# Window sums of three images on VectorE, values inside the attention's loop, and a new order of the tail

### Which function is being tuned?

```python
# t: tokens after the attention (layer 2); q = _ln_t(t)
dw = depthwise_conv(q, 9 taps); pw = grouped 1x1 conv of dw      # TensorE, "point"
ca = (pw + b) * q                                                # "gate"
kern = einsum('blhi,hki->blhk', ca, ak_w) + ak_b                 # "kernels"
w = softmax(kern, axis=-1)                                       # maxima, exponents, weights
v = q @ pt_w.T + pt_b                                            # "values"
win = vp[:, idx]                                                 # 9 shifted copies of v
out = einsum('blkhd,blhk->blhd', winh, w)                        # "slide" (weigh) and "sum"
t = t + out
t = t + _L2_ffn_ref(_ln_t(t), ...)   # needs maxima and minima over all tokens before it can start
```

### What does the change do?

Halves 0 to 5 (images 0 to 2, `ADDED = 3`) are summed by VectorE, with five additions in place, and TensorE sums the other ten halves. Eight halves are weighed within the attention's loop, where it was four; no sum by TensorE is in the loop any more. The values of seven images are made in the loop, where it was four. The list of the tail has a new order, and SyncE's stores and loads are put in another order: the feed-forward weights are loaded after the last store of values, not after the fourth.

```diff
-        VALUES_AT = (84, 87, 92, 98)
-        HALVES_AT, SUMS_AT = (92, 96, 101, 104), (97, 98, 103, 106)
+        VALUES_AT = (84, 86, 88, 90, 94, 98, 108)
+        ADDED = 3
+        HALVES_AT = (92, 93, 95, 97, 100, 102, 105, 109)
...
-        SLIDING = [("stats", 7), ("slide", 4), ("finish", 0), ("point", 6), ("norm", 7), ("values", 4), ("gate", 6), ("turn", 7), ("columns", 7), ("sum", 4),
-                   ("slide", 5), ("values", 5), ("finish", 1), ("sum", 5), ("slide", 6), ("range", 2), ("round", 2), ("sum", 6),
-                   ("values", 6), ("slide", 7), ("finish", 2), ("sum", 7), ("point", 7), ("slide", 8), ("gate", 7), ("values", 7),
-                   ("kernels", 3), ("sum", 8), ("slide", 9), ("maxima", 3), ("exponents", 3), ("sum", 9), ("weights", 3), ("range", 1),
...
+        SLIDING = [("stats", 7), ("norm", 7), ("point", 6), ("gate", 6), ("sum", 6), ("turn", 7), ("columns", 7), ("finish", 0),
+                   ("slide", 8), ("sum", 7), ("finish", 1), ("slide", 9), ("finish", 2), ("values", 7), ("sum", 8), ("final_norm", 0),
+                   ("range", 2), ("round", 2), ("final", 0), ("finish", 3), ("slide", 10), ("sum", 9), ("point", 7), ("gate", 7),
+                   ("kernels", 3), ("slide", 11), ("final_norm", 1), ("sum", 10), ("maxima", 3), ("exponents", 3), ("weights", 3),
+                   ("range", 1), ("final", 1), ("sum", 11), ("final_norm", 2), ("finish", 4), ("slide", 12), ("final", 2), ("slide", 13),
...
@@ load_windows
-                else:
-                    sp.wait_ge(sp_summed, half - 3)
+                elif half - 4 < 2 * ADDED:
+                    sp.wait_ge(sp_added, half - 3)
+                else:
+                    sp.wait_ge(sp_summed, half - 3 - 2 * ADDED)
+                sp.wait_ge(v_stored[b % 2], 16 * (b // 2 + 1))
@@ SyncE's order, the end of it
+            store_values(6)
+            load_windows(8)
+            load_windows(9)
+            load_columns(7)
+            store_values(7)
+            load_weights()
+            for half in range(10, 2 * NB):
                 load_windows(half)
@@ GpSimd, copy_columns
-                pool.wait_ge(ln2.rstd_ready, b + 1 if b < NB - 1 else ln2f.first + 1)
+                pool.wait_ge(ln2.rstd_ready, b + 1)
@@ TensorE, conv_values
+                pe.wait_ge(ln2.ut_ready, ln2.first + b + 3)
@@ VectorE, weigh_values
+                if b < ADDED:
+                    dve.wait_ge(sp_used, half + 1)
+                    step(vec.tensor_tensor(values[:, 0:4, :], values[:, 0:4, :], values[:, 4:8, :], ALU.add))
+                    step(vec.tensor_tensor(values[:, 0:2, :], values[:, 0:2, :], values[:, 2:4, :], ALU.add))
+                    vec.tensor_tensor(values[:, 0, :], values[:, 0, :], values[:, 1, :], ALU.add)
+                    dve.wait_ge(att.added, b + 1)
+                    step(vec.tensor_tensor(res[:, half, :], res[:, half, :], values[:, KW - 1, :], ALU.add))
+                    vec.tensor_tensor(res[:, half, :], res[:, half, :], values[:, 0, :], ALU.add).then_inc(sp_added, 1)
```

More of the change, by code:

```diff
@@ new lines, in conv_attn_hybrid_kernel @@
+        SLIDING = [("stats", 7), ("norm", 7), ("point", 6), ("gate", 6), ("sum", 6), ("turn", 7), ("columns", 7), ("finish", 0),
[3 more added lines that the diff above has]
+                   ("range", 1), ("final", 1), ("sum", 11), ("final_norm", 2), ("finish", 4), ("slide", 12), ("final", 2), ("slide", 13),
+                   ("sum", 12), ("finish", 5), ("final_norm", 3), ("final", 3), ("sum", 13), ("slide", 14), ("slide", 15), ("extremes", 0),
+                   ("extremes", 1), ("final_norm", 4), ("final", 4), ("sum", 14), ("finish", 6), ("extremes", 2), ("extremes", 3),
+                   ("final_norm", 5), ("final", 5), ("sum", 15), ("extremes", 4), ("quantise", 0), ("final_norm", 6), ("extremes", 5),
+                   ("finish", 7), ("final", 6), ("turned", 0), ("final_norm", 7), ("final", 7), ("extremes", 6), ("extremes", 7),
+                   ("copy", 0)]
@@ L418, in conv_attn_hybrid_kernel @@
             sem, ("sp_ones", "sp_conv", "sp_ca", "sp_vmm", "sp_vpad", "sp_kern", "sp_sub", "sp_exp", "sp_step"))
-        sp_used, v_ones = map(sem, ("sp_used", "v_ones"))
+        sp_used, sp_added, v_ones = map(sem, ("sp_used", "sp_added", "v_ones"))
         f_loaded, f_wmr, f_wmt, f_pow, f_powd, f_stat, f_turned, f_diag, f_statd, f_dc, f_csb = map(
@@ L728, in _ @@
             sp.wait_ge(v_padded, 16 * 2)
-            for b in range(NB):
+            for b in range(3):
                 store_values(b)
                 if b:
[L732 to L740, removed]
+                    load_windows(2 * b - 2)
+                    load_windows(2 * b - 1)
+            store_values(3)
+            load_windows(4)
+            load_columns(5)
+            store_values(4)
+            load_windows(5)
+            load_windows(6)
+            store_values(5)
+            load_windows(7)
+            load_columns(6)
+            store_values(6)
[5 more added lines that the diff above has]
+            for half in range(10, 2 * NB):
                 load_windows(half)
@@ L1281, in sum_window @@
                 bank = ps[:, 2 + b % 2, st * C:(st + 1) * C]
-                if b == 0:
+                if b == ADDED:
                     pe.wait_ge(att.p_ready, NB * NH)
-                after(pe, sp_first, b - 1)
+                after(pe, sp_first, b - 1 - ADDED)
                 for k in range(KW):
@@ L1289, in turn_weights @@
             def turn_weights(_):
-                pe.wait_ge(sp_first, NB)
+                pe.wait_ge(sp_first, NB - ADDED)
                 pe.wait_ge(att.o_copied, 3 * NB)
@@ L1310, in _ @@
                       lambda b, tt, h: v1[:, 2 * b + tt, h, :], prob_t, wproj, slot_loaded,
-                      hooks((TURN_AT, turn_norm), (POINT_AT, convolve), (KERN_AT, kernels), (VALUES_AT, conv_values),
-                            (SUMS_AT, sum_window)))
+                      hooks((TURN_AT, turn_norm), (POINT_AT, convolve), (KERN_AT, kernels), (VALUES_AT, conv_values)))
             def final_turn(b):
@@ L1748, in copy_sum @@
                     return
-                act.wait_ge(sp_summed, half + 1)
+                act.wait_ge(sp_summed, half + 1 - 2 * ADDED)
                 nc.scalar.activation(res[:, 2 * b:2 * b + 2, :], ps[:, 2 + b % 2, 0:2 * C].rearrange("p (t c) -> p t c", c=C),
@@ L1755, in _ @@
                       hooks((tuple(i + 1 for i in TURN_AT), copy_norm),
-                            (NORM_AT, norm_batch), (tuple(i + 1 for i in SUMS_AT), copy_sum),
+                            (NORM_AT, norm_batch),
                             (EXPONENTS_AT, kernel_exponents), (tuple(i + 1 for i in VALUES_AT), copy_values)))
@@ L2320, in weigh_values @@
                                   ALU.mult).then_inc(sp_used, 1)
+                if b < ADDED:
[6 more added lines that the diff above has]
+                    vec.tensor_tensor(res[:, half, :], res[:, half, :], values[:, 0, :], ALU.add).then_inc(sp_added, 1)
             def sum_statistics(b):
-                dve.wait_ge(sp_first, b + 1)
+                if b < ADDED:
+                    dve.wait_ge(sp_added, 2 * b + 2)
+                else:
+                    dve.wait_ge(sp_first, b + 1 - ADDED)
                 tiles = slice(2 * b, 2 * b + 2)
```

### What did one profiled run look like?

The page is one execution under the profiler, slowest core; times in us unless marked ns, Lnnn a source line. Parts: engine busy times, 40 slices in busy tenths (PEclk is TensorE's granted clock), DMA queues, the critical chain, the costliest instruction groups (busy, mean ns, idle before and its releaser), DMA issues.

```text
span 538.3 us, 8141 instructions; the slowest of 8 cores (521.5 to 538.3 us)
## 1 busy us (share of the span) xinstructions
PE 434.0 (81%) x2891; PEld 324.1 (60%) x2891; DVE 346.2 (64%) x815; ACT 225.1 (42%) x452; POOL 107.5 (20%) x156
## 2 busy tenths in 40 slices
PE   4369799989898797999998986989928373895997
PEld 3243346469675565666676966978813162453996
DVE  5899626656476475666655535679678887872432
ACT  3355532152145365465544111314257690661331
POOL 5210112411024020112111217006411151000100
PEclk9669869787769897999999997999967777866699
DMA  6400005644867816745134574855005301400000
GB/s 143 95 5 0 0 0 163 207 159 142 266 162 219 215 51 147 175 121 117 26 87 164 188 230 120 272 207 187 1 0 168 67 1 54 124 1 2 0 2 15
DMA packets 37924, 57.88 MB, mean 108 GB/s; under 512 B 7382, under 2 KB 33068, under 8 KB 36860
## 3 DMA queue, kind: packets, MB, share of 16 engines
q1 hardware_dynamic: 35884, 53.83, 35.1%
q10 hardware_dynamic: 2000, 3.54, 2.2%
HBM read 37.44 MB, written 12.44 MB: 93 GB/s over the span
## 4 chain that ended last, share of the span: by engine, by line
PE 54%; DVE 20%; SPq 8%; ACT 5%; DMA 5%; issue 4%; POOL 2%; ACTq 1%; DVEq 0%; POOLq 0%
PE ps L1286 9%; PE ps L1188 6%; PE ps L1203 4%; PE ps L1250 4%; PE ps L1521 3%; PE ps L991 3%; SPq L600 3%; PE ps L1511 3%; PE ps L978 3%; PE ps L1021 2%; PE ps L960 2%; DVE arena L2448 2%; PE ps L1273 2%; SPq L588 2%; SPq L612 2%
## 5 line engine op out<-in xcount | busy, mean ns | idle before, releaser
L1973 DVE TENSOR_REDUCE nmx<-ps 128x2 f32<-128x512 f32 x96 | 64.0, 682 | 41.5 <-PE ps L960 41.4
L1545 ACT ACTIVATE arena<-ps 128x512 f32<-128x512 f32 x96 | 55.6, 590 | 69.1 <-PE ps L978 68.7
L960 PE MATMUL ps<-k_slot,q_slot 112*128 112x256 f32 x192 | 47.4, 342 | 6.0 <-DMA q_slot<-scr_relw_low 3.4
L1286 PE MATMUL ps<-arena,ident 128*128 128x192 f32 x288 | 51.7, 336 | 0.0
L978 PE MATMUL ps<-q_slot,k_slot 114*128 114x256 f32 x192 | 45.6, 323 | 5.7 <-DMA q_slot<-nmx_rows 5.6
L1286 PEld LDWEIGHTS ps<-arena,ident 128*128 128x128 f32 x288 | 49.2, 198 | 0.0
L960 PEld LDWEIGHTS ps<-k_slot,q_slot 112*128 112x128 f32 x192 | 34.2, 220 | 15.7 <-issue 6.2
L978 PEld LDWEIGHTS ps<-q_slot,k_slot 114*128 114x128 f32 x192 | 31.7, 205 | 11.8 <-DMA q_slot<-nmx_rows 6.3
L2318 DVE TENSOR_TENSOR arena<-arena 128x1728 f32<-128x1728 f32 x16 | 30.9, 1950 | 11.1 <-DMA arena<-v_rows 11.1
L1188 PE MATMUL ps<-arena,wqkv 96*96 96x512 f32 x64 | 36.1, 725 | 2.1 <-ACT arena L1616 2.1
L991 PE MATMUL ps<-arena 128*17 128x256 f32 x384 | 26.6, 397 | 0.0
(11 more groups left out here) (346 smaller groups left out, 936.7 us busy)
## 6 DMA issues: line engine op xcount, KB each, us to landing
arena<-v_rows SPq DMA_DIRECT2D x16, 864.0 KB, 5.8
q_slot<-scr_q_top SPq DMA_DIRECT2D x12, 192.0 KB, 4.6
k_slot<-scr_k_top SPq DMA_DIRECT2D x12, 192.0 KB, 3.7
arena<-in_L_ffn_w_dram SPq DMA_DIRECT2D x1, 2304.0 KB, 10.5
q_slot<-arena SPq DMA_DIRECT2D x18, 96.0 KB, 2.7
arena<-arena SPq DMA_DIRECT2D x8, 197.9 KB, 5.0
arena<-arena SPq DMA_DIRECT2D x8, 197.8 KB, 5.6
arena<-arena SPq DMA_DIRECT2D x8, 197.6 KB, 6.6
```

The lines of the kernel that those rows point to most:

```text
L960: last = nc.tensor.matmul(ps[:, SCORE_BANKS[j % 3], st * S:(st + 1) * S], q[0:-2, st * P:(st + 1) * P], k[0:-2, :], start=True, stop=True)
L1286: nc.tensor.matmul(bank, ident[:, :], windows[half % 4][:, k, :], start=k == 0, stop=False)
L1545: nc.scalar.activation(probs[:, i % 8, :], ps[:, 2 + i % 2, :], ACT.Exp).then_inc(a.p_ready, 1)
L1973: vec.tensor_reduce(mine, ps[:, SCORE_BANKS[j % 3], :].rearrange("p (t s) -> p t s", s=S), AX, ALU.max, negate=True).then_inc(a.mx_ready, 1)
```

### How fast was the old version?

| what | value |
|---|---|
| time, median of 3 | 536.52 us (536.18 to 536.72) |
| the profiled execution | 539.99 us, span 538.3 us on core 0 |
| spans of the other cores | 521.5 to 532.1 us |
| PE busy | 434.0 us (81%) |
| DVE busy | 346.2 us (64%) |
| ACT / POOL busy | 225.1 / 107.5 us |
| chain that ended last | PE 54%, DVE 20%, DMA queue of SP 8% |
| window sums, L1286, PE | 288 matmuls, 296.2 to 386.5 us |
| weighing, L2318, DVE | 16 instructions, 285.3 to 378.3 us |
| window loads (16) | 5.8 us from issue to landing |
| feed-forward weights' load | 10.5 us from issue to landing, issued at 317 us |

### What happened to the run time?

Run time went up by 1.8%.

The changed kernel takes 547.06 us (median of 4, 543.68 to 548.54) against 536.62 us before: ratio 1.0183, 95% interval 1.013 to 1.0236. It is slower by about 10 us, where 10 us less was forecast.

The account below looks back on a forecast made before the run. TensorE was taken to carry the chain from about 280 us to the last sum. The tail's 9.8 us, less some 3 for a later start, plus some 3 for image 7's rows, gave 536.5 - 10 = 526.5 us, range 519 to 534.

Parts of the forecast that it names:

- The tail gains 9.8 us, and the gate of image 7 comes about 3 us sooner: Behind image 7's norm: TensorE has nine sums left instead of twelve, 9.8 us less; image 7's rows gain some 3 us.
- 12.8 were counted: Image 7's norm to last sum: 9.8 us from fewer sums, some 3 us from its rows no longer standing behind sums.
- the strongest way to the other side: Late feed-forward weights stall gate, kernels and last four halves by 10.5 us, loop ends 6 us late: 539 us; slower 0.08.
- the kernel before's gap on TensorE from 320 to 340 us: In the tail: TensorE half idle around 320 to 340 us, at a clock of 0.83; the gap was to stay.
- The statistics of image 7 come about when they did, perhaps 3 us later: Loop's end: freed by TensorE, the loop becomes VectorE's; image 7's norm comes about when it did, perhaps 3 us later.
- 22 us of work against 20 us of VectorE's idle time: Ahead of image 7's statistics: 14.4 us of additions and 7.8 of weighings against idle 12.5 and somewhat over 8 us.
- the low clock only behind the loop: TensorE around 320 to 340 us: clock of 0.83, where the first sum took 5.12 us.
- The change takes 19.6 us off TensorE, and 10 of them reach the end: Whole chain: six of sixteen sums leave TensorE, 19.6 us; 10 us reach the end, last sum at about 377 us.

### Why was the prediction wrong?

The main cause of the slower time is the new place of the feed-forward weights' load, behind the last store of values. With that load alone put back to where the columns of image 6 are loaded, the kernel is level with the one before (ratio 1.0002, interval 0.9957 to 1.0046) instead of 1.0183. Without the load's move the change would have been a draw and not a gain, because a second step failed too: what TensorE saved, VectorE's additions took. The forecast was 526.5 us and the time is 547.06 us; with the load put back and, besides, four of the five additions left out (done by nobody), it took 528.81 us, so that each of the two steps accounts for about half of the miss.

**The tail gains 9.8 us, and the gate of image 7 comes about 3 us sooner.** This was the largest miss. From the variance of image 7 to the last sum the kernel before takes 62.75 us (28.3 + 34.45, medians of the eight cores) and the changed one 58.6 us: 4.2 us less where 12.8 were counted. The rest went into a stall. The load was issued at 340 to 343 us and the chain waited 12.39 us for it; VectorE stood still 14.7 us at the range of the weights, with the gate of image 7 behind it, and TensorE 12.5 us at the kernels' matmul. With the load early the same stretch is 48.6 us (20.5 + 28.1), so that the tail's gain was there, 14 us of it. Most of it came from work moved ahead into the attention's loop, and not from sums given to VectorE: with the load early and all sixteen sums on TensorE the stretch is 51.85 us (22.55 + 29.3), 10.9 us less than before. The prediction named this stall as the strongest way to the other side, with 10.5 us of landing, a loop's end 6 us late and a time of 539 us. It gave that case too little weight and too small a size, for the stall was 14.7 us and the loop's end came 9.2 us later, behind scores that were 2.4 us later. The load stands behind the store of image 7's values, whose matmul comes behind the norm of image 7, so it is late in every run. In the four kernels that load the weights there, VectorE stood still for them for 14.7, 18.0 and 18.8 us, and in the fourth, which asks for them later, 15.33 us for the window behind them. It was a consequence of the order in the diff, not a risk. Nor was it only VectorE's wait: with the range of the weights moved behind the softmax, and the load left late, VectorE waited 15.33 us for a window load issued behind the weights, and the gate came hardly earlier (27.45 us after the variance, against 28.3). The Trainium skill, page "DMA: Bandwidth & Descriptors", section "Issuing engines are not separate DMA queues", says that transfers from all issuing engines run on the same 16 DMA engines and interleave. Here SyncE issued both the weights and the windows, so this trace does not test several issuers; it shows the 16 engines busy 0.97 of the time from 340 to 360 us, while both were under way.

The prediction also kept the kernel before's gap on TensorE from 320 to 340 us, and called the engine half idle there. Its row has 14.19 us busy of 20, under a third idle; in the changed kernel that stretch is full (20.00 us), and the gap stands from 340 to 360 us (8.65 us busy), which is the stall.

**The statistics of image 7 come about when they did, perhaps 3 us later.** They came 9.2 us later, counted from the last scores (39.55 against 30.35 us), and those were 2.4 us later themselves, since two more groups of values, 1.3 us each, now stand ahead of them (25.1 against 22.7 us). The size of the additions was about right: 2.64 us a half measured, 2.4 estimated. What failed is the setting off of 22 us of work against 20 us of VectorE's idle time as if the two could be poured together. That idle time was VectorE waiting for TensorE on the way to image 7: from 280 to 320 us of the kernel before 17.3 us of VectorE's waits end with a matmul and 2.2 us with a window load. Now the work stands in VectorE's queue ahead of what TensorE waits for. TensorE waited 4.95 us for ScalarE's copy of the attention output of image 6, while ScalarE had waited 5.39 us for VectorE's subtraction behind two weighed and added halves, and 5.29 us for the norm of image 6. With four of the five additions left out the first of these waits is 1.44 us, as in the kernel before, and the second is gone. Those additions are 13.7 us of VectorE's time (six times 0.96 + 0.56 + 0.36 + 0.35, with the gaps), and without them the loop's end fell by 10.35 us to 29.2 us. So about three quarters of them were on the path.

The page "VectorE: DVE Perf Modes" of the Trainium skill, section "The TRN2 errata — SBUF-src ops pay a fixed extra latency per instruction", gives (N + 151)/0.96 ns for an fp32 addition of N elements. The trace agrees: 0.96, 0.56 and 0.36 us measured for additions of 768, 384 and 192 elements, and 1.96 us for the multiplication of 1,728. That fixed part is why five pieces cost more than one pass over as many elements.

**A second price of the freed TensorE: its clock.** The prediction kept the low clock only behind the loop. In the changed kernel TensorE had 5 us of waiting right behind the last scores, and its clock fell from full (2.4 GHz) to half (1.2 GHz): 0.51 from 300 to 310 us, 0.67 from 300 to 320 us, where the kernel before had 1.00. The work left to it ran at half speed: eight matmuls of the projection 2.93 us for 1.57, sixteen of the kernels 3.75 us for 1.93. The Trainium skill, page "TensorE: Matmul & The Clock Gate", section "What's actually happening", has the array at 1.2 GHz when idle and at 2.4 GHz when busy, and the two levels are seen here. Part of the work taken off is thus paid back by what remains: the sums' row fell by 19.1 us and TensorE's busy time by 10.0. With all sixteen sums on TensorE and the load late, the clock stayed at 1.00 from 280 to 340 us, where the changed kernel had 0.77. What the low clock alone costs at the end was not measured.

**The change takes 19.6 us off TensorE, and 10 of them reach the end.** The sums are off it, 19.1 us of its busy time. But with TensorE doing all sixteen sums again and the load late, the kernel took 549.2 us (ratio 1.0175), and with TensorE doing them and the load early 538.7 us (ratio 0.9997): in neither place can the two ways to sum be told apart. With the load early and four additions left out, and done by nobody, it took 528.8 us (ratio 0.9815). That is the gain that was forecast from moving the sums, and it is there only if nobody has to do the additions instead.

**The sum.** From the first values matmul to the last sum the change costs 2.4 us (values) + 9.2 (loop's end) + 0 (gate) - 4.15 (sums) = 7.45 us. Another 2.7 us come behind the last sum (151.35 against 148.65 us), 1.9 of them between the last matmul of the feed-forward layer and the choice of the experts (54.95 against 53.0 us), where the code is the same. Together 10.2 us, against 10.4 us between the two medians. The last term goes with the clock that TensorE was granted. Between 24 and 32 us after the last feed-forward matmul, seven cores of the kernel before had 0.79 and took 51.5 to 53.1 us to the choice of the experts; its core 0 had 0.61 and took 55.0 us, and all eight cores of the changed kernel had 0.50 to 0.64 and took 54.9 to 57.3 us. Why the clock comes out one way or the other there stays open: the term's median is 150.65 to 151.5 us in six of the seven changed kernels and 148.5 us in the one with the range of the weights moved.

### What carries over to other kernels?

When a load is moved in an issuing queue, write down what it now stands behind and who waits for it first; a wait that sat in slack becomes the path if the load is tied to the very chain that ends last, and moving the consumer only passes the wait on to the next transfer in the queue. Idle time of an engine between two halves of a dependency chain is no room for independent work that is placed in front of the chain's next link: ask how much of it can run without making the next link late. And taking matmuls from a TensorE that stays on the path is worth less than their time, if the gaps let its clock fall.

### What was not expected of the hardware?

- With VectorE's wait for the weights taken away from ahead of the gate, and the load left late, a wait of nearly the same length (15.33 us after 14.7 us) stood at the window load behind them.
- Two separate stalls of about 10 us each, in a row on one chain, were each worth 1.8% alone (1.0002 and 1.0006 against 1.0183) and 3.7% together (0.9815). Neither hid the other, although the load's stall grew from 14.7 to 18.0 us when VectorE came to it earlier.
- Three of the five additions of one half took 0.3 us longer each than in another half (1.26, 0.86 and 0.66 us for 0.96, 0.56 and 0.36), the same amount whatever their size. All three ran while GpSimd copied columns (L900, 288.57 to 291.83 us). Over the eight cores of the changed kernel 20 of the 240 additions took at least 0.3 us longer, all of them beside such a copy; five more touched one for 0.35 us or less and took no longer, and neither did those beside GpSimd's arithmetic for the norm. No run here moves the copies, so that this is an observation and not a shown cause:

```profile
288.57 3.26 POOL L900 COPY arena<-arena 32x528 f32<-32x528 f32 x3 [9.74 <-ACT arena L1729]
289.20 1.26 DVE L2335 TENSOR_TENSOR arena<-arena 128x768 f32<-128x768 f32 x1
290.50 0.86 DVE L2336 TENSOR_TENSOR arena<-arena 128x384 f32<-128x384 f32 x1
291.39 0.66 DVE L2337 TENSOR_TENSOR arena<-arena 128x192 f32<-128x192 f32 x1
```
